# Reflections with the scaled sums kept in PSUM: VectorE's multiplication written in place

### What is the reference?

```python
w = w * rsqrt(sum(w * w, -1) + 1e-6)          # 56 unit vectors of length 8 per sequence and head
beta = 2 * sigmoid(x @ Wb)
A = einsum('bshd,brhd->bhsr', w, w)
L = tril(A, -1) * beta[..., None]
Mlow = tril(einsum('bshd,bjhd->bhsj', w, k), -1)
C = solve_triangular(L, Mlow, lower=True, unit_diagonal=True)
G = tril(einsum('bthd,bshd->bhts', q, w) * beta[:, :, None, :])
S = einsum('bthd,bjhd->bhtj', q, k) - G @ C
logits = S * scale + Fc[..., :, None] - Fc[..., None, :]      # then a causal softmax, values, Wo
```

### Which lines change?

The multiplication of the sums no longer writes its own tile in SBUF but the PSUM columns that it read; the subtraction takes its second input from there. The PSUM banks are therefore free for the sums of reflection n+2 after the subtraction and not after the multiplication. The tiles of before are given up; as part of their place is later read as padding, GpSimd clears 384 columns of it once at the start.

```diff
-        X_of = {"E": R1.take(HB * (NK - 2) * T8), "Q": R1.take(HB * (NK - 1) * T8), "F": early[:, 2 * HB * NS + 784:2 * HB * NS + 1568]}
+        behind = R1.take(HB * (NK - 2) * T8 + HB * (NK - 1) * T8)
...
             pool.wait_ge(s_rep, 2)
+            pool.memset(behind[:, 0:2 * NK * 128 - HB * (2 * NK - 3) * T8], 0.0).then_inc(s_const, 1)
             for c in range(NK - 1):
...
                 target, shape, (_, bw) = operands(n)
-                size = width_of(kind, step)
-                x = four_d(X_of[kind], kind, step, size)
                 two = ps[:, 2 * (n % 2):2 * (n % 2) + 2, :].rearrange("p r n -> p (r n)")
+                x = four_d(two, kind, step, width_of(kind, step))
                 dve.wait_ge(s_U, n + 1)
-                dve.tensor_tensor(x, four_d(two, kind, step, size), bw.broadcast_to(shape), ALU.mult).then_inc(s_X, 1)
+                dve.tensor_tensor(x, x, bw.broadcast_to(shape), ALU.mult).then_inc(s_X, 1)
                 dve.wait_ge(s_X, n + 1)
                 if kind == "F":
                     dve.wait_ge(s_Tq, T8 * half + step)
...
                 if n >= 2:
-                    pe.wait_ge(s_X, n - 1)
+                    pe.wait_ge(s_K, n - 1)
...
                         pe.wait_ge(s_prep_ev, NPREP)
-                        pe.wait_ge(s_X, 2 * NR)
+                        pe.wait_ge(s_K, 2 * NR)
```

### What did one profiled run look like?

How to read it: one execution, slowest core, us unless ns; L and a number is a source line. 1 busy time by engine, 2 the same in 40 slices (tenths; PEclk the granted TensorE clock), 3 DMA queues, 4 the chain that set the end, 5 groups by cost and what they waited for, 6 DMA issues and landing times.

```text
span 709.6 us, 20838 instructions
## 1 busy us (share of the span) xinstructions
PE 615.0 (87%) x8906; PEld 420.7 (59%) x8906; DVE 441.3 (62%) x827; ACT 296.3 (42%) x596; POOL 175.2 (25%) x330
## 2 busy tenths in 40 slices
PE   5978679785876687999999979888899999999994
PEld 2544346544765574666666667666665666776672
DVE  1688878999266676777777559999733322322244
ACT  3831072223443352444444444544534444444441
POOL 7112222233124451122212431333420100000043
PEclk9999786997567698999999999999989999999998
DMA  4000000000003945798875200000003122211101
GB/s 96 0 1 1 0 3 4 5 1 2 5 4 90 215 108 133 176 208 203 202 189 142 75 2 2 3 2 0 2 1 136 67 81 82 80 22 61 68 14 39
DMA packets 27801, 44.82 MB, mean 63 GB/s; under 512 B 12491, under 2 KB 21373, under 8 KB 27715
## 3 DMA queue, kind: packets, MB, share of 16 engines
q1 hardware_dynamic: 27715, 43.56, 24.3%
HBM read 41.66 MB, written 1.89 MB: 61 GB/s over the span
## 4 chain that ended last, share of the span: by engine, by line
PE 54%; DVE 26%; ACT 8%; issue 8%; POOL 2%; DMA 1%; DVEq 0%; ACTq 0%; POOLq 0%
PE ps L1760 13%; PE ps L1747 11%; PE ps L1572 7%; DVE small L1205 4%; PE ps L1537 4%; ACT R L889 3%; PE ps L1487 2%; PE ps L1619 2%; DVE R L1049 2%; DVE R L1038 2%; DVE R L1053 2%; DVE R L1287 2%; PE ps L1647 2%; PE ps L1423 1%; DVE small L1282 1%
## 5 line engine op out<-in xcount | busy, mean ns | idle before, releaser
L914 ACT ACTIVATE hid<-ps,b1e 128x448 f32<-128x448 f32 x128 | 75.9, 633 | 89.0 <-PE ps L1747 81.0
L1760 PE MATMUL ps<-hid,w2r 128*128 128x448 f32 x256 | 102.3, 543 | 0.8 <-DVE qx L1383 0.8
L1374 DVE TENSOR_TENSOR R<-ps,R 128x448 f32<-128x448 f32 x32 | 20.0, 625 | 107.5 <-PE ps L1760 100.2
L1760 PEld LDWEIGHTS ps<-hid,w2r 128*128 128x128 f32 x256 | 48.5, 191 | 40.3 <-issue 39.5
L1572 PE MATMUL ps<-R,qtr 32*56 32x384 f32 x1024 | 58.1, 514 | 6.1 <-ACT R L889 5.6
L1747 PE MATMUL ps<-xh,w1h 128*128 128x448 f32 x128 | 57.7, 451 | 0.0
L1116 DVE STREAM_TRANSPOSE R<-R 128x1536 f32<-128x1536 f32 x32 | 55.0, 1754 | 0.1
L1487 PE MATMUL ps<-R,blockones 128*128 128x512 f32 (+9 forms) x108 | 40.8, 497 | 8.3 <-DVE R L1038 8.3
L1747 PE MATMUL ps<-xh,w1l 128*128 128x448 f32 x128 | 47.6, 372 | 0.0
L1747 PE MATMUL ps<-xl,w1h 128*128 128x448 f32 x128 | 47.3, 370 | 0.0
L1690 PE MATMUL ps<-R 125*56 125x128 f32 x768 | 45.3, 274 | 0.0
(11 more groups left out here) (281 smaller groups left out, 1279.9 us busy)
## 6 DMA issues: line engine op xcount, KB each, us to landing
R<-in_ctx SPq DMA_DIRECT2D x16, 1344.0 KB
R<-ewk SPq DMA_DIRECT2D x8, 896.0 KB, 5.6
qtr<-qkeep SPq DMA_DIRECT2D x64, 56.0 KB
R<-in_ctx SPq DMA_DIRECT2D x16, 156.0 KB
w1r<-in_L_ffn_W SPq DMA_DIRECT2D x8, 256.0 KB, 5.5
w2r<-in_L_ffn_W SPq DMA_DIRECT2D x8, 256.0 KB, 2.9
res<-in_x SPq DMA_DIRECT2D x1, 896.0 KB, 6.8
qkeep<-qx SPq DMA_DIRECT2D x8, 112.0 KB, 2.0
```

What stands on the lines that cost most here:

```text
L914: nc.scalar.activation(hid[:, n % 2, f, :], ps[:, 1 + f, 0:CW], ACT.Relu, bias=b1e[:, e % 2, f:f + 1]).then_inc(m_relu, 1)
L1760: mm = pe.matmul(ps[:, out_bank(n), 0:CW], w2r[:, e % 2, f, :], hid[:, n % 2, f, :], start=(f == 0), stop=(f == FC - 1))
```

### How fast was the old version?

| | us |
|---|---|
| median of 3 runs | 713.05 (712.94 to 717.41) |
| profiled execution, its own time | 711.43 |
| its span | 709.6 |
| VectorE busy | 441.3 (62%) |
| TensorE (PE) busy | 615.0 (87%) |
| GpSimd (POOL) busy | 175.2 (25%) |
| chain that ended last | PE 54%, DVE 26%, ACT 8%, issue 8%, POOL 2% |

### What did the forecast say?

The prediction took the kernel, where the change acts, to be mostly bound by VectorE. Subtractions freed of GpSimd's hold gain 2.2 us and perhaps 0.3 us comes back: -1.9 us, a little perhaps swallowed, giving 711.4 us, range 708.0 to 714.8.

### What happened to the run time?

Change in run time: -0.79%.

| | before | after |
|---|---|---|
| median, us (15 runs each, side by side) | 713.71 (712.10 to 717.41) | 709.63 (706.30 to 712.49) |
| ratio of the runs, 95% interval | | 0.9921 [0.9904, 0.9938] |
| profiled execution, its own time | 711.43 | 709.77 |
| its span | 709.6 | 708.0 |
| VectorE busy | 441.3 | 437.2 |

The kernel became 0.8% faster: 4.1 us by the medians, 5.6 us by the ratio. The two profiled executions differ by 1.7 us only, because the one of before was quicker than each of its 15 timed runs. So the traces are read here stage by stage, and the whole is read from the timed runs.

What follows compares the result with a forecast made beforehand.

Steps and rivals of the forecast that it cites:

- VectorE sets the pace from 36 to 90 us: Around the change, VectorE's product, multiplication and subtraction of the reflections, with TensorE's sums between, mostly bound the kernel.
- TensorE's stricter wait costs nothing: Sums of reflection n: their product is issued after the subtraction of reflection n-2, so waiting for that subtraction adds no time.
- The extra memset on GpSimd stays off the chain: On GpSimd, the added clearing falls before its long wait for ScalarE's transposes, so it costs nothing.
- 2.2 us from seven subtractions, as those of the second half meet no GpSimd work: First half, on the chain: seven VectorE subtractions fall from 1140 to 825 ns with one input in PSUM, 2.2 us gained.
- 0.3 us comes back, as the next product inherits the hold: VectorE's product after the subtraction has two SBUF inputs and inherits what is left of GpSimd's hold, perhaps 0.3 us in all.
- Writing and rereading PSUM might cost 60 ns per reflection, 2.8 us in all: Strongest opposing case: each dependent subtraction is delayed, 2.8 us over 46 reflections, more than the gain; kernel at 714.0 us.
- A little is swallowed in TensorE's stretches: On the chain, TensorE's stretches may take back a little of the -1.9 us; no size was given.

### Why was the prediction right, and where its size was off?

**The main cause of the outcome.** In the first half, GpSimd's query product held VectorE's subtraction of the E reflections (those on the entering vectors) for as long as both inputs of the subtraction lay in SBUF. The subtractions of 640 columns took 1140 ns on average, up to 1.66 us; with one input in PSUM they take 821 ns under the same GpSimd work. The hold itself was worth 2.5 us: 0.2, 0.5, 0.7 and 0.8 us on four subtractions and 0.3 us on a product. TensorE waited longer for the held VectorE and then ran its sums at a lower clock, so that in the traces the time from 54 to 92 us became 5.9 us shorter once the hold was gone. That this carries the gain was shown from both sides. Writing in place only in these 8 of 46 reflections gave a ratio of 0.9941 [0.9915, 0.9968], and writing in place in the other 38 gave 1.0005 [0.9983, 1.0027]. Leaving the data in SBUF and cutting GpSimd's products of the first half to one group of columns in 112 gave 0.9925 [0.9898, 0.9953], as much as the change itself with 0.9921 [0.9904, 0.9938].

The Trainium skill, "SBUF — State Buffer", section "Who interferes with whom", states this rule: a VectorE instruction with two SBUF inputs contends with a GpSimd instruction that reads SBUF, and one with at most one SBUF input does not, outside modes that this instruction does not have. The traces agree: 1.54 us against 0.82 us for the same subtraction beside a GpSimd product of 2.22 us.

**The number.** The forecast was 711.4 us in a range of 708.0 to 714.8, from a sum of -1.9 us, a little of it given back. The measured median was 709.63 us, a gain of 4.1 us by the medians and 5.6 by the ratio. The mechanism was foreseen, and the size was not: that the median fell inside owes something to the width of the range.

**VectorE sets the pace from 36 to 90 us.** Right in the main, but it left out what counted. About a third of the chain from 36 to 92 us lay on TensorE before the change (its lines L1487, L1453 and L1504 have 16.9, 11.5 and 6.0%).

**TensorE's stricter wait costs nothing.** Right: put in alone it gave a ratio of 0.9979 [0.9946, 1.0012], in which no difference shows. The stretch from the sums of the fourth F reflection (at 54 us) to ScalarE's first copy behind the first half (at 92 us) stayed at 37.12 us (37.15 before).

**The extra memset on GpSimd stays off the chain.** Right, by the trace: it takes 0.42 us at 9.24 us, and GpSimd then waits 18.3 us for ScalarE before its first product.

**2.2 us from seven subtractions, as those of the second half meet no GpSimd work.** Right: 7 x (1140 - 821) = 2.2 us, all of it on four of the seven. The subtractions of 640 columns in the second half took 825 and 821 ns.

**0.3 us comes back, as the next product inherits the hold.** Wrong in sign for the first half, but small. There the hold did not move on; the product behind the longest held subtraction even fell from 1.08 to 0.82 us, so that 2.5 us were gained and not 1.9. In the second half two such products of two SBUF inputs were held after the change, at 100.63 and 135.12 us: they took 1.08 and 1.17 us, where these eight took 0.82 us on average before. Other instructions were held less there, as told below.

**Writing and rereading PSUM might cost 60 ns per reflection, 2.8 us in all.** It cost a quarter of that. The multiplication of 640 columns rose from 808 to 825 ns, and all 46 together from 31.2 to 31.9 us. The subtraction still begins 0.04 us after the multiplication ends (72.91 after 72.05 + 0.82), and its own length does not suffer (825 and 821 ns).

**A little is swallowed in TensorE's stretches.** This is the step that was mis-sized: the sum of -1.9 us took TensorE's times as fixed and expected them to take something away, and in the traces they added to the gain. Near the end of the first half TensorE idles while VectorE is held: 1.90 us in front of one group of sums and 2.15 in front of another, 1.19 and 1.06 after the change. Behind these idle times its granted clock fell before the change, 0.76 and 0.72 of full speed over two stretches, and groups of matmuls took 2.83, 2.92 and 2.99 us, near what its lower level of 1.2 GHz would give. After the change it stayed at 2.4 GHz there (granted clock 1.00), and they took 1.58, 1.56 and 1.67 us. The stretch became 5.9 us shorter, 37.15 to 31.26 us: 2.5 us of it is the hold, 0.7 us is VectorE waiting for the first slow group, and 2.65 us is the slow sums at the end (5.75 us from them to ScalarE's copy, 3.10 after).

That the clock falls in this stretch because of the idle time was tested by filling it. With matmuls that nobody reads placed in TensorE's waits of the kernel before, the hold stayed (1141 ns), the granted clock was 1.00, the sums took 1.58 and 1.56 us, and the stretch shrank from 37.15 to 33.69 us. So in these traces 3.5 us of the 5.9 is the clock, and the 2.4 us that are left are the hold.

**What is not settled.** The 5.9 us don't reach the end whole. Three traces with the hold average 114.5 us from the same start to the end of the reflections, and three without it 110.1: 4.4 us are left there. The rest goes in the second half of the reflections, where TensorE's clock is at about 0.8 of full speed for a while either way; which wait takes it was not isolated.

The hold of the second half is a rival for a part of the gain, as the traces have 8.3 us of it before and 6.3 after. It does not follow the gain, though: with the other 38 reflections in place it is 6.5 us and nothing is gained, and with the eight E reflections of the first half in place, or with small products on GpSimd, it is 6.9 and 7.0 us and the gain is there. No run took it away alone.

And the filled kernels show that a gain in the stretch is no gain of the kernel by itself. The one built on the kernel before was 0.6% slower than that kernel in the whole (ratio 1.0061 [1.0029, 1.0093]) in spite of its shorter stretch. The one built on the changed kernel was no faster than the kernel before (1.0005 [0.9978, 1.0033]); the changed kernel without such matmuls was not measured beside it, on that chip. What is lost, and where, was not found. In their traces the time from the end of the reflections to the end of the kernel is 542.0 and 545.4 us, against 536.5 to 540.8 in the other six, but these are single executions. So the clock's share is shown for the stretch. That it also stands in the kernel's 4 to 5.6 us is argued and not shown: the hold of the first half alone is worth less (2.5 us), and the one timed run that gave the clock back by itself got slower.

### What carries over to other kernels?

When a two-input VectorE instruction has an odd mean in one stage and its usual length in another, look at its single rows (here four of seven carried all of it), at what GpSimd runs beside it and at where both inputs lie. Look at short instructions too: one of 16 columns was held from 0.19 to 1.69 us. If one of the two inputs is a TensorE result that is only passed through, leaving it in PSUM removes the hold for next to nothing (here 0.7 us over 46 instructions, against 2.5). Price a shorter wait between VectorE and TensorE with the granted clock of the stretch beside it, since the same matmuls can cost nearly twice as much where TensorE has idled longer (2.92 against 1.56 us here). But take the worth for the whole kernel from timed runs: a stretch that filler matmuls made 3.5 us shorter in the trace went with a kernel that was 0.6% slower.

### What did the runs show of the hardware that was not expected?

- A VectorE multiplication that reads and writes the same PSUM columns, followed by a subtraction that reads them, ran at the pace of SBUF: 825 and 821 ns for 640 columns, against 818 ns for a product with both inputs and the output in SBUF.
- GpSimd's work held a VectorE instruction of 16 columns from 0.19 to 1.69 us, nine times its usual time.
- Matmuls that fill three idle times of the first half brought TensorE's granted clock there from 0.76 and 0.72 to 1.00, and yet the kernel became 0.6% slower as a whole. In the changed kernel, where the clock there was at 1.00 already, such matmuls went with a time equal to that of the kernel before (1.0005), where the change alone had 0.9921 in another set of runs.
- Two executions of kernels with the same code in the last 540 us differ there by up to 4.3 us (536.5 and 540.8), more than the direct effect that this study was after.
